# Two transformer blocks on eight cores: x loaded whole first, the first conditioning product shared by TensorE and VectorE, the first query and key projections in four banks

## The edit

The second half of x is loaded before any weight. The conditioning weights of the first norm are stored with channels as rows in their scale half: TensorE multiplies them by the vector (one column), and VectorE makes the shift half with two fused multiply-and-add instructions. VectorE takes the statistics of both halves before it normalises either. GpSimd clears two buffers at its very start rather than after the V weights. ScalarE rounds both first weight chunks before its scale and shift. Queries and keys of the first pair go to four banks by token halves and are copied out by halves.

```diff
@@ sync
         load_x(0)
+        load_x(1)
         for c in order:
...
-            if c.index == 0:
-                load_x(1)
@@ gpsimd
-        pool.wait_ge(pool_setup, 3)
+        pool.memset(k_diag[:, :, :], 0.0).then_inc(pool_setup, 1)
+        pool.memset(v_diag[:, :, :], 0.0).then_inc(pool_setup, 1)
+        pool.wait_ge(pool_setup, 5)
         norm_std(0)
-        scale_ada_0(2)
-        scale_ada_0(3)
         norm_std(1)
         do_split("qk0_0a", "qk0_0b", "v0_0", "v0_1")
-        pool.memset(k_diag[:, :, :], 0.0).then_inc(pool_setup, 1)
-        pool.memset(v_diag[:, :, :], 0.0).then_inc(pool_setup, 1)
@@ tensor
+        def ada_0():
+            pe.wait_ge(*chunks["ada0"].arrived)
+            pe.wait_ge(vectors_in, 16)
+            w = chunks["ada0"].raw[:, 0:CHUNK // 2].rearrange("p (t c) -> p t c", t=KT)
+            for c in range(KT):
+                for kt in range(KT):
+                    ins = mm(bank[ADA_BANK][:, c:c + 1], w[:, kt, c * P:c * P + P],
+                             cond_by_channel[:, kt:kt + 1], start=(kt == 0), stop=(kt == KT - 1))
+            ins.then_inc(ada_0_done, 1)
...
+        keep_warm(9)
         norm_turn(0)
-        keep_warm(9)
+        keep_warm(4)
+        ada_0()
         norm_turn(1)
-        for half in range(2):
-            h_ready(half)
-            project(0, 0, 0, PROJ_BANK, tokens(half), half and sig[0].q_proj)
-            project(0, 0, 1, O_BANK, tokens(half), half and sig[0].k_proj)
+        h_ready(0)
+        project(0, 0, 0, FIRST_BANKS["q"][0], tokens(0), sig[0].first_q_proj)
+        project(0, 0, 1, FIRST_BANKS["k"][0], tokens(0), sig[0].first_k_proj)
+        h_ready(1)
+        project(0, 0, 1, FIRST_BANKS["k"][1], tokens(1), sig[0].k_proj)
+        project(0, 0, 0, FIRST_BANKS["q"][1], tokens(1), sig[0].q_proj)
@@ scalar
-        sum_ada_0()
-        do_round("qk0_0a")
+        do_round("qk0_0a", "qk0_0b")
         h_out(0)
         h_out(1)
-        do_round("qk0_0b")
-        q_high(0, 0, PROJ_BANK)
-        k_high(0, 0, O_BANK)
+        first_high(0, 0)
+        first_high(1, 0)
+        first_high(1, 1)
+        first_high(0, 1)
@@ vector
+        def shift_ada_0(c):
...
+            dve.scalar_tensor_tensor(out=weights, in0=weights, scalar=1.0, in1=cond, op0=ALU.mult,
+                                     op1=ALU.mult, accum_out=ada_sums[:, 0, KT + c:KT + c + 1])\
+                .then_inc(ada_0_done, 1)
...
-        for i in range(HT):
-            norm_stats(0, i)
-        scale_ada_0(0)
+        for m in range(2):
+            for i in range(HT):
+                norm_stats(m, i)
         norm_apply(0)
-        scale_ada_0(1)
-        for i in range(HT):
-            norm_stats(1, i)
+        norm_apply(1)
+        for c in range(KT):
+            shift_ada_0(c)
         ada_out(0)
-        norm_apply(1)
         h_out(0)
         h_out(1)
-        q_low(0, 0, PROJ_BANK)
-        k_low(0, 0, O_BANK)
+        first_low(0, 0)
+        first_low(1, 0)
+        first_low(1, 1)
+        first_low(0, 1)
```

More of the change, by code:

```diff
@@ L30 @@
 PIECE = 256
+ADA_BANK = 2
 SLOTS = 4
@@ L49 @@
 CTX1_BANKS = [2, 3]
+FIRST_BANKS = {"q": (7, 4), "k": (6, 5)}
 V0_BANKS = [6, 4, 5, 6, 7, 6, 7, 6]
@@ L117, in build @@
     ctx_rope = sb("ctx_rope", [P, 2, J])
-    cond_and_vec = sb("cond_and_vec", [P, D + ADA_VECS])
+    cond_and_vec = sb("cond_and_vec", [P, D + ADA_VECS + KT])
     cond, ada_vec = cond_and_vec[:, 0:D], cond_and_vec[:, D:D + ADA_VECS]
+    cond_by_channel = cond_and_vec[:, D + ADA_VECS:D + ADA_VECS + KT]
     ada_sums = sb("ada_sums", [P, 5, 4])
@@ L174, in build @@
     pool_setup = sem("pool_setup")
-    ada_0_scaled = {e: sem(f"ada_0_scaled_by_{e}") for e in ("dve", "pool")}
     ada_0_done, ada_scaled, ada_done = sem("ada_0_done"), sem("ada_scaled"), sem("ada_done")
@@ L201, in build @@
             s.probs = sem(f"{name}_probs")
+            if k == 0:
+                s.first_q_proj, s.first_k_proj = sem(f"{name}_first_q_proj"), sem(f"{name}_first_k_proj")
+                s.first_q_high, s.first_k_high = sem(f"{name}_first_q_high"), sem(f"{name}_first_k_high")
+                s.first_q, s.first_k = sem(f"{name}_first_q"), sem(f"{name}_first_k")
             s.probs_turned = sem(f"{name}_probs_turned")
@@ L315, in add_ada @@
     def add_ada(e):
-        add_chunk(f"ada{e}", a["ada_w"][e, :, :], read=(ada_done, e) if e else (ada_0_done, 4))
+        add_chunk(f"ada{e}", a["ada_w"][e, :, :], read=(ada_done, e) if e else (ada_0_done, 1 + KT))
     add_ada(0)
@@ L431, in do_split @@
                 ins.then_inc(c.done[0], 1)
[L433 to L437, removed]
         def scale_ada(e):
@@ L645, in score @@
                 for j, (lo, hi) in enumerate(((0, 0), (0, 1), (1, 0))):
-                    if j == 1 and i == 0 and a == 0:
+                    if j == 1 and i == 0 and k == 0 and s == 0:
+                        pe.wait_ge(*((z.q, 1) if a else (z.first_q, 1)))
+                    elif j == 1 and i == 0 and a == 0:
                         pe.wait_ge(z.q, s + 1)
@@ L711, in self_attention @@
                         out_begin(k, 0, 2, (z.inner, 2))
+                    if k == 0 and g == 0:
+                        pe.wait_ge(z.first_q_high, 1)
+                    elif a == 0 or g == 1:
+                        pe.wait_ge(z.q_high, s + 1)
                     if a == 0:
-                        pe.wait_ge(z.q_high, s + 1)
                         pe.wait_ge(z.k_high, s + 1)
@@ L739, in self_attention @@
                         pe.wait_ge(z.k, 1)
+                        pe.wait_ge(z.q, 1)
                         project_v(k, 0, V0_BANKS[0])
@@ L1099, in do_round @@
                 act.activation(c.high, c.raw, ACT.Copy).then_inc(c.high_done[0], 1)
[L1101 to L1107, removed]
         def h_out(m):
@@ L1140, in k_high, with first_high @@
             act.activation(k_parts(s % 2)[0], src, ACT.Copy).then_inc(z.k_high, 1)
+        def first_high(n, half):
+            z, bank_of = sig[0], FIRST_BANKS["qk"[n]][half]
+            proj = (z.q_proj, z.k_proj) if half else (z.first_q_proj, z.first_k_proj)
+            to = (k_parts(0) if n else q_parts(0, N))[0][:, tokens(half)]
+            act.wait_ge(proj[n], 1)
+            ins = act.activation(to, bank[bank_of][:, tokens(half)], ACT.Copy,
+                                 scale=1.0 if n else SCALE)
+            if half:
+                ins.then_inc(z.k_high if n else z.q_high, 1)
+            else:
+                ins.then_inc(z.first_k_high if n else z.first_q_high, 1)
         def v_out(k, u, to):
@@ L1428, in h_out @@
                 .then_inc(h_dve, 1)
-        def scale_ada_0(c):
+        def shift_ada_0(c):
             dve.wait_ge(*chunks["ada0"].arrived)
             dve.wait_ge(vectors_in, 16)
-            weights = ada_by_channel(0)[:, c, :]
-            dve.tensor_tensor(weights, weights, cond, ALU.mult).then_inc(ada_0_scaled["dve"], 1)
+            weights = ada_by_channel(0)[:, KT + c, :]
+            dve.scalar_tensor_tensor(out=weights, in0=weights, scalar=1.0, in1=cond, op0=ALU.mult,
+                                     op1=ALU.mult, accum_out=ada_sums[:, 0, KT + c:KT + c + 1])\
+                .then_inc(ada_0_done, 1)
         def ada_out(e):
@@ L1446, in ada_out @@
             else:
-                dve.wait_ge(ada_0_done, 4)
+                dve.wait_ge(ada_0_done, 1 + KT)
+            by_scale = src[:, 0:2] if e else bank[ADA_BANK][:, 0:KT]
             scale, shift = coef[:, e, 0, :], coef[:, e, 1, :]
@@ L1451, in ada_out @@
             done = coef_ready if e < 3 else coef_steps
-            dve.scalar_tensor_tensor(out=scale, in0=src[:, 0:2], scalar=1.0,
+            dve.scalar_tensor_tensor(out=scale, in0=by_scale, scalar=1.0,
                                      in1=ada_vec[:, at:at + 2], op0=ALU.add, op1=ALU.add)\
@@ L1536, in k_low, with first_low @@
             dve.tensor_tensor(low, src, high, ALU.subtract).then_inc(z.k, 1)
+        def first_low(n, half):
+            z, bank_of, at = sig[0], FIRST_BANKS["qk"[n]][half], tokens(half)
+            high, low = (t[:, at] for t in (k_parts(0) if n else q_parts(0, N)))
+            src = bank[bank_of][:, at]
+            if half:
+                dve.wait_ge(z.k_high if n else z.q_high, 1)
+            else:
+                dve.wait_ge(z.first_k_high if n else z.first_q_high, 1)
+            if n:
+                ins = dve.tensor_tensor(low, src, high, ALU.subtract)
+            else:
+                ins = dve.scalar_tensor_tensor(out=low, in0=src, scalar=SCALE, in1=high,
+                                               op0=ALU.mult, op1=ALU.subtract)
+            if half:
+                ins.then_inc(z.k if n else z.q, 1)
+            else:
+                ins.then_inc(z.first_k if n else z.first_q, 1)
         def k_cos(s):
@@ L1876 @@
         "ident": np.eye(P, dtype=np.float32),
-        "ada_w": np.stack([by_partition(w.T).reshape(P, CHUNK) for w in (
```

(8 more changed lines are left out.)

## The computation

```python
def _ada_ln(x, t, W, b):
    emb = t @ W + b
    scale, shift = jnp.split(emb, 2, axis=-1)
    mu = x.mean(-1, keepdims=True)
    var = ((x - mu) ** 2).mean(-1, keepdims=True)
    xn = (x - mu) * jax.lax.rsqrt(var + EPS)
    return xn * (1.0 + scale) + shift
...
h = _ada_ln(x, t, n1_w, n1_b)
x = _attn(h, h, q1, k1, v1, o1_w, o1_b, H) + x
h = _ada_ln(x, t, n2_w, n2_b)
x = _attn(h, context, q2, k2, v2, o2_w, o2_b, H) + x
h = _ada_ln(x, t, n3_w, n3_b)
x = _ff(h, ff_w1, ff_b1, ff_w2, ff_b2) + x
...
# the second block likewise, with rotary embeddings; one scale and shift for both attentions
```

## Where the time went without the edit

| | |
|---|---|
| median of 3 runs | 397.97 us |
| the three runs | 397.71, 397.97, 411.96 us |
| the profiled execution's own time | 397.94 us |
| its span, slowest core | 396.1 us (cores 394.9 to 396.1) |
| granted TensorE clock | 1.0 (0.999 on one core) |
| TensorE matmul busy | 364.9 us, 92% |
| VectorE busy | 290.5 us, 73% |
| ScalarE busy | 238.0 us, 60% |
| GpSimd busy | 229.9 us, 58% |
| first 20 us: TensorE, VectorE, ScalarE, GpSimd busy | 8.95, 9.51, 7.20, 9.33 us |

### Profiler output for the unedited kernel

How to read it: one execution, slowest core, us unless ns; L and a number is a source line. 1 busy time by engine, 2 the same in 40 slices (tenths; PEclk the granted TensorE clock), 3 DMA queues, 4 the chain that set the end, 5 groups by cost and what they waited for, 6 DMA issues and landing times.

```text
span 396.1 us, 7180 instructions; the slowest of 8 cores (394.9 to 396.1 us)
## 1 busy us (share of the span) xinstructions
PE 364.9 (92%) x2603; PEld 291.0 (73%) x2603; DVE 290.5 (73%) x611; ACT 238.0 (60%) x521; POOL 229.9 (58%) x334
## 2 busy tenths in 40 slices
PE   0899999999999989999999999998899989989987
PEld 0767656766666668898999998975576656888877
DVE  2678498787888995487763997558999985579472
ACT  1557666776768774358644515236989989333372
POOL 3599920030529994349840839597869972172760
PEclk9999999999999999999999999999999999999999
DMA  6833002013143223003300041410101113020000
GB/s 192 299 106 103 6 2 79 11 46 95 39 160 114 91 67 104 0 2 108 118 17 1 17 171 56 157 54 2 53 2 53 55 57 104 2 95 14 0 2 26
DMA packets 8834, 26.53 MB, mean 67 GB/s; under 512 B 1216, under 2 KB 2528, under 8 KB 8800
## 3 DMA queue, kind: packets, MB, share of 16 engines
q1 hardware_dynamic: 8512, 25.87, 20.4%
q10 hardware_dynamic: 288, 0.21, 0.3%
HBM read 25.82 MB, written 0.26 MB: 66 GB/s over the span
## 4 chain that ended last, share of the span: by engine, by line
PE 46%; DVE 24%; ACT 21%; issue 4%; POOL 4%; DMA 2%; ACTq 0%; DVEq 0%
PE bank L568 28%; ACT probs L1169 10%; PE bank L681 6%; ACT probs_t_or_rot L1176 4%; PE bank L668 4%; DVE neg_max L1570 3%; ACT probs L1183 3%; DVE probs L1590 3%; DVE qk_or_ff_low L1536 2%; PE bank L913 2%; PE bank L652 2%; DMA cond_and_vec<-cond_and_vec_dram 2%; PE bank L884 1%; DVE probs_t_or_rot L1583 1%; DVE ada_sums L1444 1%
## 5 line engine op out<-in xcount | busy, mean ns | idle before, releaser
L1169 ACT ACTIVATE probs<-bank,neg_max 128x512 f32<-128x512 f32 x96 | 65.7, 696 | 13.4 <-DVE neg_max L1570 13.4
L1570 DVE TENSOR_REDUCE neg_max<-bank 128x1 f32<-128x512 f32 x96 | 62.5, 679 | 4.8 <-PE bank L652 4.7
L668 PEld LDWEIGHTS bank<-ident,probs 128*128 128x128 f32 x384 | 41.0, 141 | 21.4 <-issue 9.9
L668 PE MATMUL bank<-ident,probs 128*128 128x128 f32 x384 | 54.2, 280 | 2.3 <-ACT probs L1183 1.6
L681 PE MATMUL bank<-probs_t_or_rot,v_or_q 128*64 128x256 f32 x384 | 46.7, 385 | 0.6
L1176 ACT ACTIVATE probs_t_or_rot<-bank 128x512 f32<-128x512 f32 x72 | 39.7, 603 | 8.2 <-PE bank L668 8.2
L1590 DVE TENSOR_SCALAR probs<-probs,recips 128x512 f32<-128x512 f32 x64 | 43.6, 722 | 1.1
L430 POOL TENSOR_TENSOR qk_or_ff_low<-stage,qk_or_ff_high 128x256 fp32r<-128x256 f32 x56 | 41.9, 780 | 3.3 <-ACT qk_or_ff_high L1099 2.7
L568 PE MATMUL bank<-h_high,qk_or_ff_high 128*128 128x256 f32 (+1 forms) x150 | 38.5, 338 | 4.4 <-DVE qk_or_ff_low L1536 3.2
L681 PEld LDWEIGHTS bank<-probs_t_or_rot,v_or_q 128*64 128x64 f32 x384 | 26.9, 136 | 17.7 <-issue 7.4
L568 PE MATMUL bank<-h_low,qk_or_ff_high 128*128 128x256 f32 (+1 forms) x150 | 35.6, 319 | 2.2 <-DVE h_low L1427 2.2
(11 more groups left out here) (139 smaller groups left out, 883.2 us busy)
## 6 DMA issues: line engine op xcount, KB each, us to landing
stage<-w_out_dram SPq DMA_DIRECT2D x12, 512.0 KB, 3.5
stage<-w_qk_dram SPq DMA_DIRECT2D x7, 512.0 KB, 5.5
stage<-w_ff_dram SPq DMA_DIRECT2D x6, 512.0 KB, 3.6
stage<-ada_w_dram SPq DMA_DIRECT2D x5, 512.0 KB, 3.8
stage<-w_v_dram SPq DMA_DIRECT2D x4, 512.0 KB, 6.4
stage<-w_xq_dram SPq DMA_DIRECT2D x4, 512.0 KB, 3.6
stage<-ctx_k_dram SPq DMA_DIRECT2D x4, 384.0 KB, 4.0
stage<-ctx_v_dram SPq DMA_DIRECT2D x4, 384.0 KB, 6.3
```

The lines of the kernel that those rows point to most:

```text
L668: ins = pe.transpose(bank[TURN_BANKS[i % 2]][:, jt * P:jt * P + P], probs[:, i, jt * P:jt * P + P], ident[:, :])
L1169: act.activation(probs[:, i, :], bank[SCORE_BANKS[i]][:, :], ACT.Exp, bias=neg_max[:, n % 8:n % 8 + 1], scale=1.0, accum_out=sums[:, n % 8 ...
L1570: dve.tensor_reduce(neg_max[:, n % 8:n % 8 + 1], bank[SCORE_BANKS[i]][:, :], AX.X, ALU.max, negate=True).then_inc(z.neg_max, 1)
```

## Measured

The kernel needs nearly the same time, 0.37% more.

The kernel became slightly slower: the median is 399.75 us against 398.12 of the kernel before, timed beside it, and the ratio is 1.0037 (95% interval 1.0025 to 1.005). The forecast was 394.2 us. In some executions of either kernel (8 of 19 before, 1 of 19 after) the cores of one die show a lower granted clock and the time is longer, and from here on medians and ratios leave these out.

A forecast was written before the change was run, and what follows sets the result against it. The prediction took one serial start to bound the kernel: first score near 17, 3 us early, plus 0.8 us from VectorE's normalisations, giving 394.2 us, range 391.8 to 396.8.

The forecast's parts named there:

- The second half of x lands near 7 us: At the kernel's start: issued ahead of the conditioning weights, this load lands at 7 us, so statistics end near 8.2.
- The norms end near 11 us, the coefficients follow near 12.1, and h_t starts 1.5 to 2 us early: At the start: four norm applications of at most 0.78 us, two products and coefficients, then h_t ahead of 13.81.
- The sum: The prediction's addition of stage times along the start, from x landing to the first score near 17, 3 us early.
- The second half of h follows at once, and GpSimd gains about 5 us on the V split, so that V is no limit: At the start, after h_t: no gap between halves; GpSimd gains about 5 us on V and 1.9 from the memsets.
- The waiting of GpSimd that the forecast counted as removed: At the start: GpSimd's wait until 17.19 for ScalarE's rounding of the second weight chunk behind h_t would go.
- Only a half-width copy stands between the projections and the scores: Before the first score: about 0.4 us for the last half's copy instead of two full copies of 0.60 us.
- The first projections still run slowly: TensorE's first projections, before the scores: 0.63 us a pair, against 0.41 later.
- VectorE's later normalisations gain another 0.8 us: VectorE's normalisations meet less GpSimd work, estimated to gain another 0.8 us.
- The risk that the forecast named: If x's second half still lands at about 9.5, conditioning weights behind it: first score near 21, time 399 us.

## Looking back

### Why the prediction was wrong

The main cause of the gain that turned into a small loss: the change starts GpSimd's split of the V weights while VectorE is still making h for the first projections, and the two engines slow each other on SBUF. VectorE's eight instructions from the first h_t to the last h_low take 5.9 us (13.05 to 18.98, median of the eight cores) instead of 3.5 us (13.54 to 17.00). With nothing altered but a wait that holds the V split until h is done, they took 3.5 us again, the first score came at 18.84 instead of 20.52, the first product on the V weights at 22.21 instead of 23.91, and the kernel took 397.83 us instead of 399.75. So the meeting of the two engines costs 1.9 us. The reverse bears it out: in the kernel before, with ScalarE's rounding moved ahead of h so that GpSimd starts V at 15.8 instead of 18.3, the eight instructions took 5.3 us, the first score came 1.9 us later, and the kernel took 400.23 us against 398.2.

The two engines' meeting is not the whole distance to the forecast of 394.2 us, a gain of 3.8 us. With the V split held, the middle one of the eight cores ends at 394.2 us instead of 395.8, and at 395.6 in the kernel before: on the middle core 1.6 us of the missing 4.0 are the meeting's, and 2.4 are not.

Point by point:

- The second half of x lands near 7 us: right. It came at 7.31 on the middle core. With the old order of loads in the changed kernel it came at 9.54 and the kernel took 401.09 us, so the order earns the changed kernel's middle core 1.8 us.
- The norms end near 11 us, the coefficients follow near 12.1, and h_t starts 1.5 to 2 us early (near 12): half right. The norms ended at 10.28, but the coefficients began at 12.34 and VectorE's h_t at 13.05, only 0.5 us earlier than in the kernel before. The sum gave the four one-column matmuls no time. TensorE's product took 1.71 us, shown as eight passes behind four warming matmuls, and the coefficients waited for it. The second coefficient instruction, beside GpSimd's split of the first weight chunks, took 0.25 to 0.71 us instead of 0.16. With the whole product on VectorE instead, the coefficients began at 12.54, since its last two instructions then met that split and took 0.94 and 0.93 us instead of 0.42.
- The second half of h follows at once, and GpSimd gains about 5 us on the V split, so that V is no limit: this is the step that failed. The second statement is true by itself: V was ready at 19.61 instead of 23.50, before the V product's start at 23.91. But the sum kept VectorE's work on h at its length in the kernel before, 3.5 us, where GpSimd was nearly idle beside it: 0.58 us busy of the 3.30 us from 14.00 to 17.30 on one core, against 3.22 us after. With the V split beside it this work took 5.9 us: the subtractions grew from 0.42 to 0.81 and 0.89 us, the rounding from 0.29 to 0.65. The waiting of GpSimd that the forecast counted as removed (2.72 us until 17.19) had been what kept h undisturbed.
- Only a half-width copy stands between the projections and the scores: right, and even better, since the first score product started as the last projection ended (20.52 and 20.59) where it waited 0.78 us before.
- The first projections still run slowly: right in pace, 0.63 us a pair (on the slowest core 0.40 only from about 20 us on), but mis-sized in the sum. From h_t near 12 to a first score at 17 the sum leaves 5 us. With the V split held this took 6.0 us (12.80 to 18.84), because the 24 matmuls of the first projections filled 5.2 us of it without a break; in the kernel before they took 4.2 us (3.8 to 5.2). Why they kept the slow pace for longer stays open: the profile gives the granted clock as 1.00 in the whole stretch.
- VectorE's later normalisations gain another 0.8 us: not seen at the end. In the profiled executions the middle core stood 0.23 us behind the kernel before at ScalarE's second copy of transposed probabilities (33.21 against 32.98) and 0.20 us ahead in the first feed-forward layer (214.38 against 214.58). But over all executions it ends 0.2 us behind, about as far as the V product was (0.17). The 64 normalisations of probabilities went from 722 to 652 ns each on the slowest core.

So the 2.4 us that the meeting of the two engines leaves are, by these rows, an h_t that was 0.5 to 1.0 us late even with the V split held (12.80), projections about 1.1 us too long, and 0.8 us of later gain that did not stay. These are differences between the sum and the traces; no run removed one of them alone.

All this leaves the middle core at 395.8 us against 395.6. Most of the measured loss is in the metric, which is the slowest of eight cores. It stands 1.85 us above the middle one in the changed kernel and 1.0 us before, and a spread that changes was no term of the forecast. Loading x first in the kernel before widened it to 1.65 us; with the old order in the changed kernel it was 1.4, which is within that kernel's own scatter. So the order of loads probably bears a part of the spread; the size of this part, and what the rest is, stays open. TensorE's clock dips are not it: they are as common before (54 of 288) as after (23 of 144).

The risk that the forecast named (x landing at 9.5, the first score near 21, 399 us in all) came near the measured times by luck: x did not land late, and the first score (20.52) was late for another reason.

The Trainium skill, in "SBUF — State Buffer", section "Who interferes with whom", states that a VectorE instruction with two inputs in SBUF contends with a GpSimd instruction that reads SBUF, that a cast can do so when it runs in a 2-port mode, and that one with at most one SBUF input outside those modes does not. The trace agrees for the subtractions, which have two inputs in SBUF (0.42 us alone, 0.81 and 0.89 us beside GpSimd), and for h_t, which comes from PSUM (538 against 544 ns). The rounding grew from 0.29 to 0.65 us; in which mode it ran no run shows. By that rule the forecast could have been corrected from the timeline before: h_low and the V split are such a pair. GpSimd's first group of four lengthened too, from 2.32 us on the slowest core before to 2.74.

### What to carry to other kernels

Before moving GpSimd's work earlier, look at what VectorE does in the time that it moves to: durations read from a stretch where GpSimd waits do not hold beside it, and here VectorE's rounding and subtractions in SBUF took twice as long. An idle engine may be what a critical one lives on, so hold background work by a wait until the critical stretch is over, if its own result is not due sooner. With eight cores that are timed by the slowest, compare the middle core and the spread apart: a change can leave the one and widen the other. And when a start is moved forward, give every stage on the new path its own length in the sum, TensorE's slow first passes included.

### What the hardware showed that was not expected

- A one-column product was as dear as a 256-column one at the start. TensorE's four conditioning matmuls appear as eight passes:

```profile
11.15 1.71 PE L617 MATMUL bank<-cond_and_vec,stage 128*128 128x1 f32 x8
```

  That is 0.21 us a pass. The 256-column projections a few us later start every 0.21 us as well (0.42 us from pair to pair, 17.23 and 17.65 on that core).

- TensorE's granted clock fell to 0.50 (1.2 GHz) on two cores of the changed kernel's profiled execution in the second block. The stretches on core 2: stretch, length, busy us and instructions of TensorE matmul, weight load, VectorE, ScalarE, GpSimd, granted clock, DMA share, GB/s.

```profile
274.00:278.00 4.00, 2.63 (x12) 1.39 (x12) 3.02 (x8) 2.75 (x9) 2.58 (x3) 1.00 0.00 0
278.00:280.00 2.00, 1.59 (x9) 1.35 (x10) 1.56 (x3) 2.00 (x5) 1.92 (x3) 0.77 0.00 0
280.00:282.00 2.00, 2.00 (x11) 1.68 (x12) 1.91 (x6) 2.00 (x5) 2.00 (x4) 0.50 0.00 0
282.00:284.00 2.00, 2.00 (x16) 1.51 (x13) 1.42 (x4) 1.14 (x4) 2.00 (x4) 0.88 0.00 0
```

  Ahead of the fall TensorE was busy 2.63 of 4 us. Against a core without it the dip cost about 1.2 us, and it is found in about one core execution in six of either kernel.

- The same load took different times on cores that run the same program: a V chunk of the second block, issued at 229.80 us on core 7 of the changed kernel, let GpSimd start at 237.12; on core 6 it was issued at 228.28 and GpSimd started at 232.49, and on core 7 before it was issued at 229.41 and GpSimd started at 234.86. From 240 to 250 us core 7 fell back by about 1.2 us.
